# ScalarE's order of work in a fused Mamba, MLP, attention and mixture-of-experts kernel: PSUM copy ahead of the normalisation, and a reordered head

## The edit

In each slot ScalarE's `pv_evac(t - 4)` moves ahead of `norm(t - 1)`. In the head, Tanh of the gates moves from the front of ScalarE's work to a place behind the first convolution's Silu and the first copies of the projection; a load of the Exp table is put behind that Silu; the copies of the rest of the context move behind it too. TensorE's small turns (and VectorE's copies of them) move ahead of the first convolution. VectorE's mask work moves from the head to slot 16.

```diff
 # ScalarE, head
-            act.wait_ge(ld_vec, 96)
-            act.activation(tg[:, :], gates[:, :], ACT.Tanh).then_inc(tanh_done, 1)
             act.preload_act_table(ACT.Silu)
             act.wait_ge(ctxT_ps, 1)
             act.activation(ctxT[:, 0, NTAP - 1:], bank(0)[:, 0:L], ACT.Copy).then_inc(ctxT_sb, 1)
             act.wait_ge(inT_ps, 2)
             act.activation(inT[:, 1].rearrange("p j c -> p (j c)"), bank(2), ACT.Copy).then_inc(inT_sb, 1)
-            act.wait_ge(ctxT_ps, 3)
-            act.activation(ctxT[:, 1, NTAP - 1:], bank(5)[:, 0:L], ACT.Copy).then_inc(ctxT_sb, 1)
-            act.activation(ctxT[:, 2:4, NTAP - 1:], v2(bank(4), 2), ACT.Copy).then_inc(ctxT_sb, 1)
...
+            act.wait_ge(ld_vec, 96)
             conv_silu(0)
+            act.preload_act_table(ACT.Exp)
+            act.wait_ge(ctxT_ps, 3)
+            act.activation(ctxT[:, 1, NTAP - 1:], bank(5)[:, 0:L], ACT.Copy).then_inc(ctxT_sb, 1)
+            act.activation(ctxT[:, 2:4, NTAP - 1:], v2(bank(4), 2), ACT.Copy).then_inc(ctxT_sb, 1)
             xdbl_evac(0)
+            act.activation(tg[:, :], gates[:, :], ACT.Tanh).then_inc(tanh_done, 1)
             middle(0)
...
 # ScalarE, every slot
             for k in range(LAST):
                 t = k - A0
+                if 0 <= t - 4 < NU:
+                    pv_evac(t - 4)
                 if 0 <= t - 1 < NU:
                     norm(t - 1)
-                if 0 <= t - 4 < NU:
-                    pv_evac(t - 4)
...
 # TensorE, head: moved ahead of conv(0, e), from behind turn_ctx(7)
+            pe.wait_ge(ld_small, 16 * 3)
+            for e in range(ND):
+                pe.transpose(bank(3)[:, e * NPROJ:(e + 1) * NPROJ], xp_n[0:NPROJ, e * P:(e + 1) * P],
+                             ident[0:NPROJ, 0:NPROJ])
+                pe.transpose(bank(3)[0:RANK, 128 + e * P:128 + (e + 1) * P], dtp_n[:, e], ident[:, :])
+                ins = pe.transpose(bank(3)[:, 384 + e * NE:384 + (e + 1) * NE], gate_n[0:NE, e * P:(e + 1) * P],
+                                   ident[0:NE, 0:NE])
+            ins.then_inc(smallT_ps, 1)
...
 # VectorE, head: moved ahead of the layer norm's statistics, from behind them
+            dve.wait_ge(smallT_ps, 1)
+            dve.tensor_copy(flat(xpT), bank(3)[:, 0:ND * NPROJ])
+            dve.tensor_copy(dtpT[0:RANK, :], bank(3)[0:RANK, 128:384])
+            dve.tensor_copy(flat(gateT[:, :, :]), bank(3)[:, 384:384 + ND * NE]).then_inc(smallT_sb, 1)
             dve.wait_ge(ld_x, 16)
...
-            masks()
             first_rest(0)
...
+                elif k == 16:
+                    masks()
```

More of the change, by code:

```diff
@@ L988, in _ @@
             ins.then_inc(ctxT_ps, 1)
[L989 to L996, removed]
             def project(g):
@@ L1373, in _ @@
             ins.then_inc(ln1_stats, 1)
[L1374 to L1377, removed]
             dve.wait_ge(ld_vec, 96)
```

## The program it belongs to

```python
x = x + tanh(g_xattn[0]) * ssm(ctx, layernorm(x))        # Mamba: conv, x_proj, softplus, scan over 256 steps, 16 states, silu gate
x = x + tanh(g_ffn[0])   * ternary_mlp(layernorm(x))     # ternary weights, relu squared quantised to 8 bits
x = x + tanh(g_xattn[1]) * attention(layernorm(x), ctx, mask)
x = x + tanh(g_ffn[1])   * moe(layernorm(x))             # 64 experts, top 8, capacity 128

def attention(x, ctx, mask):     # 16 heads of 128, 8 key/value heads
    q = (x @ Wq) ; k = ctx @ Wk ; v = ctx @ Wv           # k, v repeated for pairs of heads
    p = softmax(where(mask, q @ k.T / sqrt(128), -inf))
    return (p @ v) @ Wo
```

## Where the time went without the edit

| | us |
|---|---|
| time, median of 3 runs | 665.09 (662.25 to 666.25) |
| profiled execution, own time | 664.02 |
| its span | 662.3 |
| PE busy | 528.5 (80%) |
| DVE busy | 449.3 (68%) |
| ACT busy | 364.3 (55%) |
| POOL busy | 283.2 (43%) |

### Its profile

The page is one execution under the profiler, slowest core; times in us unless marked ns, Lnnn a source line. Parts: engine busy times, 40 slices in busy tenths (PEclk is TensorE's granted clock), DMA queues, the critical chain, the costliest instruction groups (busy, mean ns, idle before and its releaser), DMA issues. The chain is left out here.

```text
span 662.3 us, 10800 instructions
## 1 busy us (share of the span) xinstructions
PE 528.5 (80%) x2652; PEld 403.6 (61%) x2660; DVE 449.3 (68%) x1390; ACT 364.3 (55%) x992; POOL 283.2 (43%) x289
## 2 busy tenths in 40 slices
PE   5857698877899999999989889997850899999700
PEld 4522155445677777777867678986730688888500
DVE  3564978587968788777665675557631488888748
ACT  2688784664778668684645646654510355455300
POOL 2133554445665356564046117105444155555600
PEclk9986588998999999999999899999985799999955
DMA  7221657654422113200972009501267357897385
GB/s 246 67 68 25 177 169 206 193 183 163 164 96 96 31 67 96 95 1 4 310 224 74 4 2 324 194 1 69 75 197 218 113 169 240 269 297 238 100 364 214
DMA packets 88602, 96.74 MB, mean 146 GB/s; under 512 B 7234, under 2 KB 80602, under 8 KB 87530
## 3 DMA queue, kind: packets, MB, share of 16 engines
q1 hardware_dynamic: 77498, 75.66, 37.3%
q0 software_dynamic: 6144, 17.34, 7.1%
q10 hardware_dynamic: 4912, 3.17, 1.8%
HBM read 60.20 MB, written 35.78 MB: 145 GB/s over the span
## 5 line engine op out<-in xcount | busy, mean ns | idle before, releaser
L954 PE MATMUL ps<-big 128*128 128x256 f32 (+6 forms) x1856 | 439.7, 377 | 62.2 <-ACT big L850 24.8
L954 PEld LDWEIGHTS ps<-big 128*128 128x128 f32 (+2 forms) x1864 | 302.8, 183 | 154.2 <-ACT big L850 32.8
L595 POOL TENSOR_TENSOR big<-big 128x512 f32<-128x512 f32 x64 | 86.7, 1355 | 139.7 <-DVE big L1461 108.1
L630 POOL DMA_INDIRECT dispatched<-big x64 | 62.2, 972 | 84.8 <-DVE big L1657 49.8
L844 ACT ACTIVATE big<-big 128x256 f32<-128x256 f32 x128 | 57.9, 500 | 65.1 <-DVE big L1580 64.7
L659 POOL DMA_INDIRECT expert_out<-big x64 | 61.4, 959 | 56.2 <-issue 43.0
L1569 DVE CUSTOM_DVE_ANT_0 big<-ps,big 128x256 f32<-128x256 f32 x128 | 49.0, 420 | 48.9 <-PE ps L954 45.9
L833 ACT ACTIVATE big<-big 128x256 f32<-128x256 f32 x128 | 63.4, 499 | 2.3 <-DVE big L1569 2.1
L751 ACT ACTIVATE big<-big 128x255 f32<-128x255 f32 x128 | 56.9, 498 | 1.8 <-issue 0.9
L934 ACT ACTIVATE big<-ps 128x256 f32<-128x256 f32 x64 | 24.5, 383 | 41.2 <-PE ps L1313 40.8
L954 PE MATMUL ps<-big,ident 128*128 128x512 f32 x68 | 46.5, 773 | 0.6 <-POOL big L595 0.3
(11 more groups left out here) (199 smaller groups left out, 643.4 us busy)
## 6 DMA issues: line engine op xcount, KB each, us to landing
dispatched<-initrec SPq DMA_DIRECT2D x8, 1092.0 KB, 9.0
big<-dispatched SPq DMA_DIRECT2D x32, 273.0 KB
big<-state_rows SPq DMA_DIRECT2D x16, 512.0 KB, 5.4
expert_out<-zeros SPq DMA_DIRECT2D x8, 1024.0 KB, 7.6
big<-in_L_ffn_w_gate SPq DMA_DIRECT2D x32, 256.0 KB, 5.2
big<-in_L_ffn_w_up SPq DMA_DIRECT2D x32, 256.0 KB, 5.4
big<-in_L_ffn_w_down SPq DMA_DIRECT2D x32, 256.0 KB, 5.4
big<-expert_out SPq DMA_DIRECT2D x3, 2048.0 KB, 14.1
```

The source lines that it names most:

```text
L595: pool.tensor_tensor(place, hst[s % 2], c_row(s), ALU.mult).then_inc(prod_done, 1)
L630: pool.indirect_dma_start(xg_dram, bass.IndirectOffsetOnAxis(loc[:, (2 * b + h) % 4, i:i + 1], 0), rec[:, (2 * b + h) % 4, :], None).then_ ...
L954: mm = lambda o, a, b, s, e, **k: pe.matmul(o, a, b, start=s, stop=e, **k)
```

## Forecast, written ahead of the run

The prediction took TensorE to bound the attention stage. Its sum was 665.1 - 13 (attention) - 4 (head) = 648 us, with the masks at 0 to 1 us in the scan stage; range 638 to 658 us.

## Measured

Run time went down by 3.7%.

The changed kernel takes 641.07 us (median of 4 runs, 638.09 to 643.43) against 665.67 us before it, a ratio of 0.9625 (95% interval 0.9553 to 0.9696). It is 24.6 us faster.

The account below looks back on a forecast made before the run.

Parts of the forecast that it names:

- TensorE bounds the attention stage, and the copy was what it waited for: Attention, 205 to about 475 us: TensorE busy 119.4 of 125 and 116.2 of 130 us; 24.8 us idle ends with ScalarE's copy.
- Not all of it comes back: Attention stage: copying first regains some 13 us of the 24.8 us; query copy and routing slots keep the remainder.
- two thirds of the 19.4 us: Attention stage: the share of TensorE's idle time taken as regained, giving some 13 us, an estimate.
- two windows: Attention stage: two stretches of 125 and 130 us, in which TensorE is idle 19.4 us.
- one of its two reasons: Attention stage: next scores need a query copy still behind the normalisation; VectorE also holds slots with routing. Neither sized.
- A normalisation 0.36 us later is still in time: Attention slots: probabilities are transposed only a slot later, so the copy put ahead of the normalisation does not delay them.
- the strongest case for a slower kernel: TensorE waits at transposes, 64 units lose 0.1 us each, head's gain is lost: about 671 us; slower by over 1%: 0.03.
- The head, 4 us: Head: earlier convolution, Exp table load moved behind it and masks off VectorE's queue there, counted together as 4 us.
- the small turns ahead of the convolution: Head: TensorE work put before the convolution, to be subtracted from its some 2 us earlier start; no size given.
- the 2 us that were named: Head: first copies no longer wait for Tanh at 8.11 us, so the convolution at 10.65 us starts some 2 us sooner.
- slot 16 takes the masks for at most some 1 us: Scan stage: the masks return where VectorE has gaps, at a cost of 0 to 1 us.

## Review

### Why the prediction was right in its direction and mechanism, and short in two terms

**The main cause.** The kernel became faster, 665.67 to 641.07 us, mostly because ScalarE's copy of a unit's values out of PSUM no longer stands behind a normalisation that waits for VectorE's reciprocal. With this order alone changed the kernel took 645.68 us against 664.03 us, three quarters of the gain; with everything but this order changed it took 658.33 us. TensorE's waits for the copy fell from 24.8 us in 24 places to 1.5 us in 4 in the first of these and stayed at 24.8 us in the second. The reordered head is the rest, 5.7 us.

**TensorE bounds the attention stage, and the copy was what it waited for: held.** From the first to the last reciprocal it was busy 289.1 of 316.9 us before and 287.1 of 299.1 us after.

**"Not all of it comes back", 13 us of the 24.8 us: the term that was too small.** The stretch became 17.8 us shorter, and the order alone was worth 18.35 us of time. The prediction took two thirds of the 19.4 us that TensorE was idle in two windows, 205 to 460 us. The two thirds were the error, not the windows. The 64 reciprocals cut the stage into pieces that can be compared; each has its length and TensorE's idle time in it, in us:

| reciprocals | before | copy first, old head | copy first, done four times |
|---|---|---|---|
| 1st to 10th | 43.9, 4.5 | 43.6, 3.6 | 44.9, 4.9 |
| 10th to 35th | 125.4, 5.6 | 119.6, 1.1 | 125.8, 6.1 |
| 35th to 60th | 130.2, 14.5 | 117.2, 3.2 | 118.8, 3.4 |
| 60th to 64th | 17.4, 3.2 | 18.8, 4.0 | 18.3, 3.5 |

The two middle rows begin and end where the windows did before (205.1, 330.5 and 460.6 us). There the new order alone gained 18.8 us: TensorE's idle time fell by 15.6 us, from 20.0 to 4.4 us, over three quarters of it, and its recorded busy time by 3.1 us, which a share of the idle time leaves out. Outside them 0.3 us were won ahead and 1.4 us lost behind.

That something would not come back was right, and one of its two reasons. Between the first and the last reciprocal TensorE's waits for the copy fell from 23.3 to 0.6 us, while its waits for everything else rose from 3.3 to 10.7 us. The query copy that stands behind the normalisation has 0.6 us of these; VectorE has most (waits of TensorE, changed kernel, the longest of them on top):

```profile
PE ps L1232 <- DVE big L1609: 3.8, 2, 2.5
PE ps L955 <- DVE big L1453: 2.6, 2, 1.5
PE ps L955 <- DVE xres L1585: 1.8, 1, 1.8
PE ps L955 <- DVE big L1570: 1.0, 2, 0.5
PE ps L955 <- ACT big L840: 0.6, 3, 0.2
```

The first four lines are 9.2 us: routing's normalised tokens (L1609), the scan's inputs (L1453), the residual update (L1585) and the masked scores (L1570). The new ones are routing's 3.8 us and the residual's 1.8 us. So VectorE does hold the routing slots in part, but they gave as well: in one of them TensorE ran 4.74 us of matmuls without a gap while ScalarE waited 3.64 us for the reciprocal, and with the new order alone that slot, 8.8 us from reciprocal to reciprocal before, took 7.6 us.

**A normalisation 0.36 us later is still in time: held.** No wait of TensorE's transposes of the probabilities for a normalisation is among these, so the strongest case for a slower kernel, 64 units that each lose 0.1 us, did not come.

**Wait or length.** With the copy done four times in a row ahead of the normalisation, 1.63 us of ScalarE's own work instead of 0.37 us, the stretch grew by only 8.6 us, to 307.7 us. The table tells where. From the 35th to the 60th reciprocal, in which the new order gained 13.0 us, the four copies took back 1.6 us; this part of the gain is the wait for the reciprocal. From the 10th to the 35th, beside the scans, they took back 6.2 us, all of the 5.8 us gained, with ScalarE busy for 115.4 of 125.8 us. So most of what the old order cost was the wait that it put before the copy, not the 0.91 us of the normalisation: 21.7 of the 24.8 us lie behind a normalisation that had waited 1.3 us or more for the reciprocal. Whether the 6.2 us come from work in front of the projection or from ScalarE being nearly full there was not taken apart.

**The head, 4 us: too small, for three reasons that can be told apart.** Timed by itself the new head gave 5.7 us. First, the small turns ahead of the convolution were counted as a delay; putting them back behind it made the first scan 2.2 us later (28.3 against 26.1 us). About 1.0 us of that is the turns, since the projection then waits for them and, for 1.02 us, for VectorE's copies of them; the rest is a wait of 1.29 us for TensorE at a granted clock of 0.50. Secondly, the masks were given no price in the head; with them put back there the first scan was 2.8 us later. Thirdly, Tanh in front costs 2.5 us (28.6 against 26.1 us), near the 2 us that were named. With 1.0 us for the turns the three make 6.3 us; between the kernel with the old head and the new order and the one with the new head alone the first scan went from 33.0 to 26.1 us, 6.9 us, and from 32.5 us, 6.4 us, against the kernel before. The Exp load and the copies of the rest of the context, which moved too, were not timed by themselves. That slot 16 takes the masks for at most some 1 us held: 129.5 us from first scan to first reciprocal with them there and in the head.

The Trainium skill (ScalarE: Activation LUTs, Table sets) says that tanh and exp share one table set, and (What ACT_TABLE_LOAD costs) gives about 1283 ns for a load. The trace agrees: in the changed kernel Tanh follows the Exp load with no load of its own and takes 0.20 us, and each load takes 1.28 us.

The direction and the range of 638 to 658 us held. The gain of 17 us was 7.6 us short of the measured 24.6 us: by the two parts timed alone, 5.4 us of it lay in the attention term and 1.7 us in the head.

### What to carry to other kernels

In a queue that runs in order, put the work whose inputs are oldest first, above all where the engine that bounds the stage waits for it; an item that waits for a third engine belongs behind it. Find such places in the trace by a double mark: the bounding engine idle until this line, and the line before it on its engine idle until someone else. In the head of a kernel, where everything is one chain, move small work whose result is needed much later off every queue of the chain, and size it by the stretch of its own queue that it fills.

### What the runs showed of the hardware

The first convolution's 16 matmuls took 6.75 us before, and 5.98, 5.41, 5.58, 5.65, 6.56, 5.43 and 3.72 us in the other seven kernels, which is 0.42 us each in the slowest and 0.23 us each in the fastest, the changed kernel's profiled execution. These are the spacings of the clock's two levels, 1.2 and 2.4 GHz: in the kernel before, from 46 to 56 us, at a granted clock of 0.50, f32 matmuls of 256 columns start 0.43 us apart, and 18 of them from 343.0 us on, at 1.00, take 4.05 us, 0.23 us each. Yet the granted clock is printed as 1.00 for all of the first convolutions:

```profile
10.60:17.40 6.80, 6.75 (x18) 5.43 (x19) 3.36 (x16) 0.00 (x0) 2.60 (x6) 1.00 0.76 308
```

```profile
8.10:11.90 3.80, 3.80 (x19) 3.29 (x19) 0.95 (x4) 0.47 (x2) 0.00 (x0) 1.00 1.01 360
```

So at the start of an execution the matmuls' spacing is to be read, not the granted clock. With the new head the rate rose by 9 us in one execution, near 12 us in two others and near 14 us in a fourth; with the old head near 16 us or later. Idle time of up to 2.24 us ahead of them made no difference that shows, and the transfers that run then (over 300 GB/s in both stretches) were no fewer where it was fast. The Trainium skill (TensorE: Matmul & The Clock Gate, Part 1) says that an idle array starts at the lower rate and that the moment of the rise differs from run to run of one kernel; three executions of one head at 3.72, 5.41 and 6.56 us agree with that. Their first scans are at 24.4, 26.1 and 27.0 us. So the first scan of a single profile is uncertain by nearly 3 us, and two heads should be compared at like rates.
